# The next tile's work one chunk earlier, adapter products beside their own half, and a new order in the preparation

### What does this kernel compute?

```python
# first block: x [128, 32, 512], one session weight and one bias for each batch
h = einsum('bct,bch->bht', x * cmask, W_sess[sess]) + b_sess[sess]
x = x + (einsum('bht,hs->bst', gelu(h), W2) + b2) * tmask
# second block: F = 1376, adapters of rank 16
def lora_add(base, inp, A, B):
    t = einsum('bri,bni->bnr', A[lora], inp)
    return base + einsum('bor,bnr->bno', B[lora], t) * 0.5
gate = lora_add(einsum('bnh,fh->bnf', x, W_gate), x, A_gate, B_gate)
up   = lora_add(einsum('bnh,fh->bnf', x, W_up), x, A_up, B_up)
act  = silu(gate) * up
x = x + lora_add(einsum('bnf,hf->bnh', act, W_down), act, A_down, B_down)
```

### What does the change do?

Four things are done. In the tables of ScalarE, VectorE and TensorE every step of the next tile moves one chunk earlier; VectorE's first input split moves ahead of chunk 2, and its `t_lo` from behind the last chunk to chunk 9. In TensorE's `gate_up` the adapter products of a half (gate, then up) follow that half's 12 weight products; before, all 24 weight products came first and the 8 adapter products last. In VectorE's preparation both session weights are split before the first scales are computed, and the search for the largest value of the last chunks of the gate weights moves ahead of `first_out(first, 1)`. In TensorE's preparation the transposes of the first tile's input move ahead of the last four transposes of the up adapters.

```diff
 # ScalarE, step
-                    extra = {3: [lambda: hidden(n, 0), lambda: split_x(n, 1)],
-                             4: [lambda: first_out(n, 0), lambda: hidden(n, 1)],
-                             6: [lambda: first_out(n, 1)],
-                             8: [lambda: x_hi(n, 0), lambda: x_hi(n, 1)],
-                             10: [lambda: t_hi(n)]}
+                    extra = {2: [lambda: hidden(n, 0), lambda: split_x(n, 1)],
+                             3: [lambda: first_out(n, 0), lambda: hidden(n, 1)],
+                             5: [lambda: first_out(n, 1)],
+                             7: [lambda: x_hi(n, 0), lambda: x_hi(n, 1)],
+                             9: [lambda: t_hi(n)]}
 # VectorE, preparation
             x_in_lo(first, 0)
-            w_in_lo(first, 0)
+            for s in range(SPT):
+                w_in_lo(first, s)
             dve.wait_ge(s_sq_all, 1)
             scales_ab(GU_SET, SQ_A, 4, s_scale["gu_ab"])
-            w_in_lo(first, 1)
             lo_parts(0, G_A)
             x_in_lo(first, 1)
             lo_parts(G_A, G_A + 4)
             first_out(first, 0)
             lo_parts(G_A + 4, G_A + 8)
+            dve.wait_ge(s_ld["wg"], 32)
+            dve.wait_ge(s_zero["w"], 2)
+            largest(SQ_W + 2, in_wgu[:, 8 * H:FC * H])
             first_out(first, 1)
             x_max_own(first)
             lo_parts(G_A + 8, G_AB)
-            dve.wait_ge(s_ld["wg"], 32)
-            dve.wait_ge(s_zero["w"], 2)
-            largest(SQ_W + 2, in_wgu[:, 8 * H:FC * H])
 # VectorE, step
                 if has_next:
-                    extra = {2: [lambda: x_in_lo(n, 0)],
-                             3: [lambda: x_in_lo(n, 1)],
-                             4: [lambda: first_out(n, 0)],
-                             6: [lambda: first_out(n, 1), lambda: x_max_own(n)],
-                             7: [lambda: x_scale(n), lambda: x_unscale(n)],
-                             8: [lambda: x_lo(n, 0), lambda: x_lo(n, 1)],
-                             9: [lambda: lora_t(n)]}
+                    x_in_lo(n, 0)
+                    extra = {2: [lambda: x_in_lo(n, 1)],
+                             3: [lambda: first_out(n, 0)],
+                             5: [lambda: first_out(n, 1), lambda: x_max_own(n)],
+                             6: [lambda: x_scale(n), lambda: x_unscale(n)],
+                             7: [lambda: x_lo(n, 0), lambda: x_lo(n, 1)],
+                             8: [lambda: lora_t(n)],
+                             9: [lambda: t_lo(n)]}
...
                 act_max_own(t)
-                if has_next:
-                    t_lo(n)
                 act_scale(t)
 # TensorE, gate_up
                 for g in range(2):
+                    cols_f = slice(g * FP + c * P, g * FP + (c + 1) * P)
                     for h in range(HC):
                         for k, (i, j) in enumerate(PARTS):
-                            nc.tensor.matmul(bank[:, g, :], w_gu[:, h, i, columns(g)], xT[t.par][:, j, h, :],
-                                             start=g + h + k == 0, stop=False)
-                if before_lora is not None:
-                    before_lora()
-                if c == 0:
-                    pe.wait_ge(thi_ready, t.n + 1)
-                    pe.wait_ge(tlo_ready, t.n + 1)
-                    pe.wait_ge(bg_loaded[t.par], 16 * SPT * (t.pair + 1))
-
-                for g in range(2):
+                            nc.tensor.matmul(bank[:, g, :], w_gu[:, h, i, cols_f], xT[t.par][:, j, h, :],
+                                             start=h + k == 0, stop=False)
+                    if before_lora is not None and g == 0:
+                        before_lora()
+                    if c == 0 and g == 0:
+                        pe.wait_ge(thi_ready, t.n + 1)
+                        pe.wait_ge(tlo_ready, t.n + 1)
+                        pe.wait_ge(bg_loaded[t.par], 16 * SPT * (t.pair + 1))
+
                     for s in range(SPT):
                         for j in range(2):
-                            mm = nc.tensor.matmul(bank[:, g, s * P:(s + 1) * P], b_gu[t.par][s][:, columns(g)],
-                                                  tT[t.par][:, j, g, s * P:(s + 1) * P], start=False, stop=g + s + j == 3)
+                            mm = nc.tensor.matmul(bank[:, g, s * P:(s + 1) * P], b_gu[t.par][s][:, cols_f],
+                                                  tT[t.par][:, j, g, s * P:(s + 1) * P], start=False, stop=s + j == 2)
                 mm.then_inc(gu_psum, 1)
 # TensorE, preparation
-            prep_transposes(G_A + 8, G_AB)
+            prep_transposes(G_A + 8, G_A + 12)
             for s in range(SPT):
                 transposes(first, s)
+            prep_transposes(G_A + 12, G_AB)
             prep_transposes(G_AB, G_AHEAD)
 # TensorE, step
-                    extra = {3: [lambda: hidden(n, 0)],
-                             4: [lambda: first_out(n, 0), lambda: hidden(n, 1)],
-                             6: [lambda: first_out(n, 1)],
-                             8: [lambda: transposes(n, 0), lambda: transposes(n, 1)],
-                             9: [lambda: lora_t(n)],
-                             10: [lambda: transpose_t(n)]}
+                    extra = {2: [lambda: hidden(n, 0)],
+                             3: [lambda: first_out(n, 0), lambda: hidden(n, 1)],
+                             5: [lambda: first_out(n, 1)],
+                             7: [lambda: transposes(n, 0), lambda: transposes(n, 1)],
+                             8: [lambda: lora_t(n)],
+                             9: [lambda: transpose_t(n)]}
```

More of the change, by code:

```diff
@@ L1357, in gate_up @@
                     pe.wait_ge(s_plo, done)
-                def columns(g):
-                    return slice(g * FP + c * P, g * FP + (c + 1) * P)
                 for g in range(2):
+                    cols_f = slice(g * FP + c * P, g * FP + (c + 1) * P)
                     for h in range(HC):
                         for k, (i, j) in enumerate(PARTS):
-                            nc.tensor.matmul(bank[:, g, :], w_gu[:, h, i, columns(g)], xT[t.par][:, j, h, :],
-                                             start=g + h + k == 0, stop=False)
-                if before_lora is not None:
-                    before_lora()
-                if c == 0:
-                    pe.wait_ge(thi_ready, t.n + 1)
-                    pe.wait_ge(tlo_ready, t.n + 1)
-                    pe.wait_ge(bg_loaded[t.par], 16 * SPT * (t.pair + 1))
-                for g in range(2):
+                            nc.tensor.matmul(bank[:, g, :], w_gu[:, h, i, cols_f], xT[t.par][:, j, h, :],
[6 more added lines that the diff above has]
+                        pe.wait_ge(bg_loaded[t.par], 16 * SPT * (t.pair + 1))
                     for s in range(SPT):
                         for j in range(2):
-                            mm = nc.tensor.matmul(bank[:, g, s * P:(s + 1) * P], b_gu[t.par][s][:, columns(g)],
-                                                  tT[t.par][:, j, g, s * P:(s + 1) * P], start=False, stop=g + s + j == 3)
+                            mm = nc.tensor.matmul(bank[:, g, s * P:(s + 1) * P], b_gu[t.par][s][:, cols_f],
+                                                  tT[t.par][:, j, g, s * P:(s + 1) * P], start=False, stop=s + j == 2)
                 mm.then_inc(gu_psum, 1)
```

### What did one profiled run look like?

How to read it: one execution, slowest core, us unless ns; L and a number is a source line. 1 busy time by engine, 2 the same in 40 slices (tenths; PEclk the granted TensorE clock), 3 DMA queues, 4 the chain that set the end, 5 groups by cost and what they waited for, 6 DMA issues and landing times.

```text
span 1021.0 us, 21831 instructions
## 1 busy us (share of the span) xinstructions
PE 974.4 (95%) x8536; PEld 734.8 (72%) x8536; DVE 568.7 (56%) x1264; ACT 311.8 (31%) x559; POOL 302.7 (30%) x540
## 2 busy tenths in 40 slices
PE   2679889999999999999999999999999999999998
PEld 2457757868686777868687786868687786868694
DVE  5869774736465564636465563636465464636443
ACT  3846542312232322313232232312232232312211
POOL 1321216150513315150513315150523316150020
PEclk9999999999999999999999999999999999999999
DMA  9840403030300203030300203030200303030000
GB/s 208 308 152 5 169 30 109 4 109 2 110 3 28 85 4 110 4 109 1 97 16 11 103 4 109 4 109 2 91 22 4 109 4 109 3 110 1 12 22 21
DMA packets 28192, 64.18 MB, mean 63 GB/s; under 512 B 5937, under 2 KB 9210, under 8 KB 28090
## 3 DMA queue, kind: packets, MB, share of 16 engines
q1 hardware_dynamic: 20394, 34.47, 10.6%
q0 software_dynamic: 7168, 28.32, 8.4%
q10 hardware_dynamic: 528, 0.00, 0.0%
HBM read 50.98 MB, written 11.80 MB: 61 GB/s over the span
## 4 chain that ended last, share of the span: by engine, by line
PE 90%; DVE 5%; issue 3%; ACT 1%; DMA 1%; POOL 0%; POOLq 0%; DVEq 0%; ACTq 0%
PE gu_ps L1364 44%; PE d_ps L1386 22%; PE gu_ps L1376 7%; PE o_ps L1306 3%; PE h_ps L1293 3%; PE o_ps L1420 2%; PE d_ps L1391 1%; PE h_ps L1335 1%; PE o_ps L1421 1%; PE h_ps L1345 1%; DMA w_sess_g<-in_L_cond_W_sess,idx 1%; DVE w_gu L982 1%; PE d_ps L1276 1%; DVE sq_own L931 1%; PE h_ps L1336 1%
## 5 line engine op out<-in xcount | busy, mean ns | idle before, releaser
L1364 PE MATMUL gu_ps<-xT,w_gu 128*128 128x256 f16 x4224 | 490.3, 273 | 1.6 <-DVE w_gu L982 1.6
L1364 PEld LDWEIGHTS gu_ps<-xT,w_gu 128*128 128x128 f16 x4224 | 406.5, 98 | 72.1 <-issue 16.5
L1386 PE MATMUL d_ps<-dn,act_t 128*128 128x512 f16 x1056 | 238.4, 379 | 2.0 <-DVE dn L982 2.0
L757 ACT ACTIVATE th<-gu_ps,u_gu 128x256 f32<-128x256 f32 x176 | 81.3, 470 | 340.7 <-PE gu_ps L1376 339.6
L1386 PEld LDWEIGHTS d_ps<-dn,act_t 128*128 128x128 f16 x1056 | 101.5, 98 | 116.3 <-ACT dn L670 2.2
L1081 DVE SCALAR_TENSOR_TENSOR silu<-th,gu_ps 128x256 f32<-128x256 f32 x176 | 73.7, 419 | 185.5 <-ACT th L757 185.5
L1376 PE MATMUL gu_ps<-tT,b_gu 128*128 128x128 f16 x1408 | 107.3, 219 | 2.3 <-DVE tT L1067 1.5
L1376 PEld LDWEIGHTS gu_ps<-tT,b_gu 128*128 128x128 f16 x1408 | 93.2, 98 | 6.8 <-ACT tT L747 1.7
L1084 DVE SCALAR_TENSOR_TENSOR act<-gu_ps,u_gu,silu 128x256 f32<-128x256 f32 x176 | 85.2, 484 | 6.2
L1122 DVE SCALAR_TENSOR_TENSOR o_tile<-d_ps,a_exp,x 128x512 f32<-128x512 f32 x32 | 24.0, 751 | 102.3 <-PE d_ps L1391 102.3
L1071 DVE TENSOR_REDUCE a_max<-act 128x1 f32<-128x256 f32 x176 | 72.6, 413 | 1.8
(11 more groups left out here) (197 smaller groups left out, 994.7 us busy)
## 6 DMA issues: line engine op xcount, KB each, us to landing
x<-in_x SPq DMA_DIRECT2D x32, 256.0 KB, 5.1
out<-o_tile SPq DMA_DIRECT2D x32, 256.0 KB, 4.8
b_up_tab<-bg_out SPq DMA_DIRECT2D x8, 352.0 KB, 3.9
wgu_st<-in_L_cond_W_down SPq DMA_DIRECT2D x2, 1376.0 KB, 8.6
wgu_st<-in_L_cond_W_gate SPq DMA_DIRECT2D x1, 2560.0 KB, 12.6
wgu_st<-in_L_cond_W_up SPq DMA_DIRECT2D x1, 2560.0 KB, 12.6
dn<-in_L_cond_A_down SPq DMA_DIRECT2D x1, 1376.0 KB, 6.6
w_gu<-in_L_cond_B_gate SPq DMA_DIRECT2D x2, 640.0 KB
```

The lines of the kernel that those rows point to most:

```text
L757: nc.scalar.activation(th[:, (t.par + c) % 2, :], gu_ps[(t.par + c) % 2][:, 0, :], ACT.Tanh, scale=u_gu[t.par][:, 0:1].bitcast(F32)).then_ ...
L1364: nc.tensor.matmul(bank[:, g, :], w_gu[:, h, i, columns(g)], xT[t.par][:, j, h, :], start=g + h + k == 0, stop=False)
L1386: nc.tensor.matmul(d_ps[s][:, :], act_t[:, i, c, s * P:(s + 1) * P], w_dn[:, c, j, :], start=first and k == 0, stop=False)
```

### What were the times without the change?

| | |
|---|---|
| median of 3 runs | 1023.03 us (1022.63 to 1024.8) |
| profiled execution, own time | 1023.03 us |
| its span, mean granted TensorE clock | 1021.0 us, 0.998 |
| TensorE matmul busy | 974.4 us, 95% |
| TensorE weight load busy | 734.8 us, 72% |
| VectorE busy | 568.7 us, 56% |
| ScalarE busy | 311.8 us, 31% |
| GpSimd busy | 302.7 us, 30% |
| chain that ended last | TensorE 90%, VectorE 5%, issue 3%, ScalarE 1%, DMA 1% |

### Did it help?

The edit cost 0.59% of the run time.

| | before | after |
|---|---|---|
| median of 12 runs each | 1024.57 us (1022.63 to 1025.89) | 1029.35 us (1026.6 to 1033.98) |
| ratio after to before, 95% interval | | 1.0059 (1.004 to 1.008) |
| profiled execution, own time | 1023.03 us | 1025.08 us |
| its span, mean granted clock | 1021.0 us, 0.998 | 1023.0 us, 0.998 |
| TensorE matmul busy | 974.4 us | 973.5 us |

The change makes the kernel slower, by 4.8 us of the medians. Three things are to be kept in mind. The changed kernel spreads over 7.4 us between its runs, the kernel before over 3.3 us. The profiled execution of the changed kernel is faster than all of the 12 runs in the table, so its trace shows the loss near its smallest (all 34 executions on record lie between 1023.36 and 1037.26 us). And the kernel before has a median of 1024.57 us over 12 runs, 1.5 us above the 1023.03 us of its first three.

The account below looks back on a forecast made before the run. The prediction took TensorE, busy for 95% of the span, to bound the kernel in the steady state. It summed 1023.0 + 1.9 (preparation) + 0.3 (first tile's chunks), all else 0, to about 1025.2 us, range 1022.3 to 1028.0.

Parts of the forecast that it names:

- The direction: Whole kernel: slower, 1025.2 us from 1023.0 us; chance 0.48 for slower by over 0.2%, 0.42 for within 0.2%.
- the start of the sum: Time of the kernel before from which the forecast counted: 1023.0 us.
- Moving the next tile's steps one chunk earlier: From the second tile on: no waits to remove, inputs still about half a microsecond ahead of need; 0 us.
- The new order inside a chunk: TensorE's matmuls in a chunk: as many and as large, switching between wide and narrow has no price; 0 us.
- The preparation: First tile: VectorE waits for the second session weight, scales start later, delay reaches first gate and up product; +1.9 us.
- without idle time: VectorE in the preparation: works without gaps up to the largest-value search ending at 54.1 us, so reordering fills nothing.
- The first tile's chunks: VectorE's input stall of about 1 us and a down-weights wait set against TensorE's mostly removed 2.5 us wait; +0.3 us.
- The strongest way named for the other side: First tile: the whole 2.5 us adapter-product wait goes, nothing replaces it, no stall in the chunks; 1022.4 us.

### Why was the prediction wrong?

The prediction was 1025.2 us with a range up to 1028.0 us; the median is 1029.35 us, 4.8 us over the kernel before where 2.2 us were forecast. The direction was right, though not for the reason given. Of the distance between 1025.2 and 1029.35 us, 1.5 us come from the start of the sum: 1023.03 us was the median of three runs, and twelve have 1024.57 us (from there the range would have ended at 1029.5 us). The other 2.6 us are the change's own. Step by step:

**Moving the next tile's steps one chunk earlier was put down as 0 us, because no waits were there to remove and the inputs "still arrive about half a microsecond ahead of need". This step failed, and it is the main cause of the loss.** The loads of that kernel take from 2.7 to 7.0 us from issue to landing, and before the change the first block's product `hidden` had a whole chunk of 3.07 us more in hand, so no wait showed this. The landings themselves stood in the trace: half a microsecond is what the middle one of 14 tiles has left once the chunk is spent, and two of the 14 have less than nothing (0.9 and 0.1 us late). In the profiled execution of the changed kernel TensorE waits five times for the split input, 2.0 us in all, and these are the five tiles whose loads took longest, 6.2 to 6.7 us; in another of its executions it waits four times, 4.7 us, once 3.1 us, with loads that landed up to 8.6 us after their issue. Behind that long wait TensorE's granted clock was 0.50, its lower level, for about 3.4 us, which cost another 1.4 us. With the changed kernel's input load issued ahead of the output store, which lands the loads 1.0 us sooner (medians of 4.7 and 3.7 us), the waits vanish and the kernel takes 1.0003 (0.999 to 1.0015) times the time before. The same edit in the kernel before gives 0.9995 (0.9985 to 1.0006): here an earlier input is worth something only where it is due early. And the earlier steps alone, with matmul order and preparation untouched, cost 3.6 us (ratio 1.0035, 1.0017 to 1.0054).

The Trainium skill bears on this. Its page DMA: Bandwidth & Descriptors, in the section Queues, rings and completion order, says that on each SDMA engine descriptors are consumed in ring order. The traces are in line with it, though they do not show the order of descriptors: a load issued behind a store on SyncE's queue has a median of 4.7 us to landing, and 3.7 us when it goes first.

**The new order inside a chunk was put down as 0 us. Its price in matmuls is 0, but it is free only beside the earlier tables.** A chunk takes 3.07 us in both orders, with 1.54 us for each half. But chunk 0 now needs the adapter's small product after 1.3 us and not after 2.6 us. With the old tables and the new order the kernel took 1047.6 us against 1025.14 us for the same kernel with the old order, 22.5 us more; its trace shows 15 waits, 14 of them of 1.1 us and one of 2.2 us, 17.4 us in all, and a steady tile of 58.95 us in place of 57.71 us. The change avoids this, because the transposes and the low part of that product are made a chunk earlier. The prediction did not look at this deadline at all; it came out at 0 us by the tables' merit.

**The preparation was put down as +1.9 us.** The mechanism was right and the size nearly so. VectorE waited 1.48 us for the second session weight, ScalarE had its first scale 1.93 us later, and the first gate product came 1.47 us later; 0.46 us were absorbed on the way. That VectorE works there "without idle time" was a misreading: in the kernel before it stands four times between 31 and 41 us, 0.53, 0.61, 0.45 and 0.40 us, each time for ScalarE. The new preparation alone costs 1.3 us (0.4 to 2.4).

**The first tile's chunks were set against each other, with +0.3 us over. This term was mis-sized in the favourable direction.** The 2.5 us wait for the masked adapter product did go, and what took its place was smaller (the wait for the down weights' low parts rose from 1.8 to 3.5 us): in the whole change the third tile's hidden product is 0.36 us ahead, though the first gate product was 1.47 us behind, so the chunks gain 1.83 us where a loss of 0.3 us was forecast. With the earlier steps alone it is 166.61 - 161.08 - 3.07 = 2.46 us ahead, of which 0.57 us stood already at the first gate product (63.94 against 64.51 us), which leaves 1.9 us.

So up to the steady tiles the changed kernel is no slower than the kernel before. The prediction had its whole loss there, where there is none in the end, and none where all of it came about. That the profiled execution took 1025.08 us, next to the predicted 1025.2 us, is luck: its parts are +1.47, -1.83 and +2.41 us, where +1.9, +0.3 and 0 us were forecast. The strongest way named for the other side was this gain of the first tile; that the loss could come from DMA landings was not among the rivals.

What stays open: how the median's 4.8 us divides in runs without a trace. Only the executions with a trace show the waits, 2.0 and 4.7 us. The earlier steps with the load ahead of the store and the old preparation were not tried either; by the 1.8 us gained in the chunks and the waits removed I estimate some 1 to 2 us less than the kernel before. The changed kernel with the old matmul order but all else new was not tried, so that the order costs nothing at all beside the new tables rests on the chunk times of the trace alone.

### What carries over to other kernels?

Before a step that waits for a DMA is moved earlier, compare its new due time with the landing in every tile of the trace, not with a typical one: the one trace of the kernel before already had two tiles of 14 that would be late, and other executions had later ones. Take a wider spread between runs as a sign that this margin is used up. Start a forecast from the median of many runs, not from the profiled one (1.5 us here). When a step is moved earlier, list the deadlines on both sides: what its inputs need (here a load from the tile before) and what its consumer allows (here the adapter product, due after 12 matmuls in place of 24); each of the two is bad alone, the earlier steps by 3.6 us, the matmul order with the old steps by 22.5 us. If a load is due soon and a store is not, issue the load first.

### What did the runs show of the hardware?

The loads of 256 KB in the steady tiles, all alike, took from 2.7 to 8.9 us from issue to landing. The mean busy share of the 16 DMA engines in the steady tiles, 0.14, says little about this: in the kernel before it was 0.84 from 329 to 337 us, while one of these loads was under way. Much of the difference goes with GpSimd's gathers of the adapters, two of which start about when the first load of a tile is issued. The eight traces have 104 such loads, counted here to the start of ScalarE's split. Of the eleven issued 0.75 us or more ahead of the second gather ten took 2.8 to 3.6 us and one 5.1 us; the other 93 took 4.6 to 8.9 us. Eight more, in the first of these tiles, had no gather for 4.9 us behind their issue and took 2.7 to 3.1 us. No run moves the gathers, so this is a pattern and not a shown cause. It also means that issuing the load first may help in two ways, by leaving the store behind and by getting ahead of a gather. In six of the eight traces the longest of these landings is that of the same tile, the load issued at 327 to 340 us; why is open.

TensorE's granted clock fell behind some waits, which made them dearer. In the steady tiles it stayed at 1.00 behind waits of up to 1.09 us and was 0.50 for about 3.4 us behind the two of 3.05 and 3.06 us, which cost 1.6 and 1.4 us on top. Earlier on, the same wait does not always do the same: behind 1.69 us in the first tile the clock stayed at 1.00 in the profile of the changed kernel, and was 0.50 from 100 to 102 us in that of the kernel with the load ahead of the store. There the next 12 gate products took 2.77 us in place of 1.47 us, and a gate product that was 0.39 us later ahead of the wait was 1.95 us later behind it (111.16 against 109.21 us). This shows in the times of a kernel whose code does not change: of 25 executions of the kernel before on one chip, the four with a mean granted clock of 0.997 or 0.998 took 1022.75 to 1023.55 us, the sixteen with 0.984 to 0.987 took 1024.06 to 1025.3 us, and the five between them 1024.66 to 1027.25 us.
